# Attention product with the exponentials as stationary operand, and the second pass masked by GpSimd selects

## The edit

The product takes 128x128 blocks of the exponentials as weights and streams V past them: V is stored with 66 columns a head, of which column 64 is one, so that 65 columns give both the product (queries in partitions) and the sum. One (head, key block) item is one to four such matmuls, one item a step, 33 steps behind the scores and so 7 behind the exponentials; the ring of exponentials has 14 blocks, not 44. Mask matmuls stay in the first pass only; in the second, GpSimd sets the upper triangle of each diagonal block of exponentials to zero with a select. VectorE adds the constant to the sums, inverts and multiplies at each unit's end, ScalarE takes over the copy of the maxima rows into `QT`, and the normalized result goes to DRAM in bf16. The FFN stage loads it with one transposing DMA a tile; the multiplication there on GpSimd is gone. The loop has 36 steps behind the last scores in place of 90.

```diff
-    u_scr = dscr("u_scr", [SEQ, NST, 128, NPAIR, 128], F32)
-    den_scr = dscr("den_scr", [SEQ, 8, 4, NPAIR, 256], F32)
-    r_scr = dscr("r_scr", [SEQ, NST, 2, NPAIR, 128], F32)
+    a_scr = dscr("a_scr", [SEQ, NST, 128, E], BF16)
...
-    V = sb("V", [128, NST * E], BF16, att)
+    V = sb("V", [128, NST * H * VW], BF16, att)
...
+                    vown.count(vector.memset(V3[:, :, DH:DH + 1], 1.0))
...
-    NPT = 44
-    LE, LX, LP, LT = 26, 18, 48, 6
+
...
+    NPT = 14
+    LE, LX, LP, LT = 26, 18, 33, 6
     NMAIN = 80 * NPAIR
...
-    NSTEP = NMAIN + LP + 42
+    NSTEP = NMAIN + LP + 3
...
-                        start=True, stop=(j < 4 * Q))
-                    if j >= 4 * Q:
-                        mm = tensor.matmul(
-                            out=bank(2 + n % 2, off + 128, off),
-                            lhsT=c_mask[:], rhs=c_ident[:], start=False,
-                            stop=True)
+                        start=True, stop=True)
                     mm.then_inc(e_ps, 1)
...
-                def product(p, Q, j):
-                    B = 4 * (NPAIR * s + p) + Q
-                    off = max(0, 128 * (j - 4 * Q))
-                    tensor.wait_ge(
-                        e_exp, NMAIN * s + 80 * p + e_pos[(Q, 1, j)] + 1)
+
+
+                def product(n, p, Q, hd, j):
+                    tensor.wait_ge(e_exp, n + 1)
+                    if j >= 4 * Q:
+                        tensor.wait_ge(e_cut, 32 * (NPAIR * s + p) + 8 * Q
+                                       + 4 * hd + j - 4 * Q + 1)
                     if j == 0:
-                        need(tensor, u_sb, B)
-                    for hd in range(2):
-                        a = E * j + 64 * (2 * p + hd)
+                        need(tensor, o_sb,
+                             8 * (NPAIR * s + p) + 2 * Q + hd - 1)
+                    for t in range(max(0, j - 4 * Q), 4):
                         mm = tensor.matmul(
-                            out=S[64 * hd:64 * hd + 64,
-                                  512 * 6 + off:512 * 7],
-                            lhsT=V[:, a:a + 64], rhs=pt(p, Q, hd, j, off),
-                            start=(j == 0), stop=(j == 4 * Q + 3))
-                    mm.then_inc(p_done, 1)
-
-                def sums(p, Q, jj):
-                    B = 4 * (NPAIR * s + p) + Q
-                    tensor.wait_ge(
-                        e_exp,
-                        NMAIN * s + 80 * p + e_pos[(Q, 1, 2 * jj + 1)] + 1)
-                    if jj == 0:
-                        need(tensor, d_sb, B)
-                    if Q == 0 and jj == 0:
-                        for hd in range(2):
-                            tensor.matmul(
-                                out=S[64 + 32 * hd:96 + 32 * hd,
-                                      512 * 7:512 * 8],
-                                lhsT=c_zero32[:], rhs=pt(p, Q, hd, 0),
-                                start=True, stop=False)
-                    for e in range(2):
-                        j = 2 * jj + e
-                        off = max(0, 128 * (j - 4 * Q))
-                        for hd in range(2):
-                            r = 64 * e + 32 * hd
-                            mm = tensor.matmul(
-                                out=S[r:r + 32, 512 * 7 + off:512 * 8],
-                                lhsT=c_one32[:], rhs=pt(p, Q, hd, j, off),
-                                start=(jj == 0 and not (Q == 0 and e == 1)),
-                                stop=(jj == 2 * Q + 1))
+                            out=S[:, 512 * (6 + hd) + 65 * t:
+                                  512 * (6 + hd) + 65 * t + 65],
+                            lhsT=pt(p, Q, hd, j, 128 * t, 128 * t + 128),
+                            rhs=V3[:, H * j + 2 * p + hd, 0:65],
+                            start=(j == 0 and t == 0), stop=(j == 4 * Q + 3))
                     mm.then_inc(p_done, 1)
...
-                    if at and at[1] in p_step:
-                        Q, kind, j = p_items[p_step[at[1]]]
-                        if kind == "sums":
-                            sums(at[0], Q, j)
-                        else:
-                            product(at[0], Q, j)
+                    if at:
+                        product(NMAIN * s + x - LP, at[0], *e_items[at[1]])
...
+                def normalize(n, p, Q, hd):
+
+                    U = 8 * (NPAIR * s + p) + 2 * Q + hd
+                    h = 2 * p + hd
+                    o3 = S[:, 512 * (6 + hd):512 * (6 + hd) + 260].rearrange(
+                        "q (i e) -> q i e", i=4)
+                    vector.wait_ge(p_done, n + 1)
+                    need(vector, o_sb, U - 1)
+                    vector.tensor_scalar(
+                        out=den[U % 2][:, 0:4].unsqueeze(2),
+                        in0=o3[:, :, 64:65],
+                        scalar1=c16[:, h:h + 1], scalar2=None,
+                        op0=ALU.add).then_inc(o_den, 1)
+                    vector.wait_ge(o_den, U + 1)
+                    vector.reciprocal(den[U % 2][:, 4:8],
+                                      den[U % 2][:, 0:4]).then_inc(o_rec, 1)
+                    vector.wait_ge(o_rec, U + 1)
+                    need(vector, o_out[U % 2], 16 * (U // 2))
+                    vector.tensor_tensor(
+                        oS[U % 2][:].rearrange("q (i e) -> q i e", i=4),
+                        o3[:, :, 0:64],
+                        den[U % 2][:, 4:8].unsqueeze(2).to_broadcast(
+                            [128, 4, 64]), ALU.mult).then_inc(o_sb, 1)
...
-                    at = stream(x, LT + 1)
-                    if at and at[1] in unit_end:
-                        P = NPAIR * s + at[0]
-                        Q, hd = unit_end[at[1]]
-                        vector.wait_ge(m_tp, 8 * P + 2 * Q + hd + 1)
-                        vector.tensor_copy(
-                            out=QT[P % 2][hd][96:128, 512 * Q:512 * (Q + 1)],
-                            in_=S[96:128, 2048:2560]).then_inc(m_row, 1)
...
-                    if at and at[1] in product_end:
-                        Q = product_end[at[1]]
-                        B = 4 * (NPAIR * s + at[0]) + Q
-                        vector.wait_ge(
-                            p_done, 60 * (NPAIR * s + at[0])
-                            + p_pos[(Q, "product", 4 * Q + 3)] + 1)
-                        need(vector, u_out[B % 2], 16 * (B // 2))
-                        vector.tensor_copy(out=uS[B % 2][:],
-                                           in_=bank(6)).then_inc(u_sb, 1)
...
+                    if at and at[1] in e_end:
+                        normalize(NMAIN * s + x - LP - 1, at[0],
+                                  *e_end[at[1]])
...
-                    old = 80 * p + e_pos[(Q, hd, j)] - NPT
-                    if old >= 0:
-                        op, pos = divmod(old, 80)
-                        oQ, _, oj = e_items[pos]
-                        scalar.wait_ge(
-                            p_done, 60 * (NPAIR * s + op)
-                            + p_pos[(oQ, "product", oj)] + 1)
+                    if n - NPT >= NMAIN * s:
+                        scalar.wait_ge(p_done, n - NPT + 1)
...
+                    at = stream(x, LT + 1)
+                    if at and at[1] in unit_end:
+                        P = NPAIR * s + at[0]
+                        Q, hd = unit_end[at[1]]
+                        scalar.wait_ge(m_tp, 8 * P + 2 * Q + hd + 1)
+                        scalar.copy(
+                            out=QT[P % 2][hd][96:128, 512 * Q:512 * (Q + 1)],
+                            in_=S[96:128, 2048:2560]).then_inc(m_row, 1)
...
-                    if at and at[1] in sums_end:
-                        Q = sums_end[at[1]]
-                        B = 4 * (NPAIR * s + at[0]) + Q
-                        scalar.wait_ge(
-                            p_done, 60 * (NPAIR * s + at[0])
-                            + p_pos[(Q, "sums", 2 * Q + 1)] + 1)
-                        need(scalar, d_out[B % 2], 16 * (B // 2))
-                        scalar.copy(out=dS[B % 2][:],
-                                    in_=bank(7)).then_inc(d_sb, 1)
...
+                    at = stream(x, LE + 1)
+                    if at and e_items[at[1]][2] >= 4 * e_items[at[1]][0]:
+                        Q, hd, j = e_items[at[1]]
+                        off = 128 * (j - 4 * Q)
+                        gpsimd.wait_ge(e_exp, NMAIN * s + x - LE)
+                        gpsimd.affine_select(
+                            out=pt(at[0], Q, hd, j, off, off + 128),
+                            in_=pt(at[0], Q, hd, j, off, off + 128),
+                            pattern=[[1, 128]], compare_op=ALU.is_ge,
+                            fill=0.0, base=0,
+                            channel_multiplier=-1).then_inc(e_cut, 1)
+                        cuts += 1
                     at = projected(x, LX + 2)
...
-                need(sync, f_aT, t - 1)
-                sync.dma_start(
```

(120 more changed lines are left out.)

9 lines of the change are left out of this document (removed).

## What the kernel has to compute

```python
scores = jnp.einsum('bhqd,bhkd->bhqk', q, k) * scale
scores = jnp.where(causal[None, None], scores, -jnp.inf)
m = jnp.max(scores, axis=-1, keepdims=True)
exp_scores = jnp.exp(scores - m)
denom = jnp.sum(exp_scores, axis=-1, keepdims=True)
C = jnp.exp(lobo_log).reshape(1, H, 1, 1)
attn = exp_scores / (denom + C)
y = jnp.einsum('bhqk,bhkd->bhqd', attn, v)
...
x = x + y @ Wo      # then layernorm, and the feed-forward block
```

## Baseline

| quantity | before |
|---|---|
| time, median of 3 runs | 3158.66 us |
| profiled execution: time; span of its slowest core | 3158.57 us; 3157.0 us |
| granted TensorE clock, mean over the span | 0.966 to 0.968 on all cores |
| TensorE matmul busy (PE) | 2864.3 us, 91% |
| weight loads busy (PEld) | 1181.8 us, 37% |
| VectorE (DVE) | 1939.8 us, 61% |
| ScalarE (ACT) | 1223.7 us, 39% |
| GpSimd (POOL) | 650.8 us, 21% |

### One profiled run, no edit

The page is one execution under the profiler, slowest core; times in us unless marked ns, Lnnn a source line. Parts: engine busy times, 40 slices in busy tenths (PEclk is TensorE's granted clock), DMA queues, the critical chain, the costliest instruction groups (busy, mean ns, idle before and its releaser), DMA issues. The chain is left out here.

```text
span 3157.0 us, 52373 instructions; the slowest of 8 cores (3147.6 to 3157.0 us)
## 1 busy us (share of the span) xinstructions
PE 2864.3 (91%) x15010; PEld 1181.8 (37%) x15010; DVE 1939.8 (61%) x3111; ACT 1223.7 (39%) x2062; POOL 650.8 (21%) x1060
## 2 busy tenths in 40 slices
PE   2789999999478999999938999999999999999997
PEld 0233333333123333333313444444444444444443
DVE  5377777777337777777715556556555655655552
ACT  1257777777225777777722111111111111111110
POOL 1333333331024555554300000000000000000000
PEclk9889999999788999999969999999999999999998
DMA  8443333323624444443562233233323323332321
GB/s 228 126 121 108 108 105 99 105 92 95 164 60 128 127 128 123 126 125 115 155 202 63 62 85 78 58 87 76 78 64 84 77 59 86 77 76 65 84 57 47
DMA packets 335312, 315.76 MB, mean 100 GB/s; under 512 B 213056, under 2 KB 286400, under 8 KB 334016
## 3 DMA queue, kind: packets, MB, share of 16 engines
q1 hardware_dynamic: 335040, 312.41, 36.8%
HBM read 212.99 MB, written 49.02 MB: 83 GB/s over the span
## 5 line engine op out<-in xcount | busy, mean ns | idle before, releaser
L903 DVE TENSOR_REDUCE nmx<-S 128x1 f32<-128x512 f32 (+3 forms) x1280 | 766.0, 609 | 276.1 <-PE S L770 156.7
L954 ACT ACTIVATE PT<-S 128x512 bf16<-128x512 f32 (+3 forms) x1280 | 665.5, 531 | 329.3 <-PE S L786 156.3
L1244 ACT ACTIVATE gates<-psG,fg 128x1024 f32<-128x1024 f32 x128 | 142.6, 1114 | 928.4 <-PE psG L1193 928.0
L770 PE MATMUL S<-KT,QT 96*128 96x512 bf16 (+3 forms) x1280 | 460.0, 360 | 35.8 <-DVE nmx L903 27.1
L1193 PE MATMUL psG<-w8g,xqT 128*128 128x512 fp8e4 x2048 | 464.3, 380 | 25.1 <-DMA xqT<-xq 13.4
L786 PE MATMUL S<-QT,KT 128*128 128x512 bf16 (+3 forms) x1280 | 445.3, 348 | 39.6 <-ACT PT L954 37.7
L1193 PE MATMUL psU<-w8u,xqT 128*128 128x512 fp8e4 x2048 | 464.5, 380 | 15.4 <-DVE gup L1304 15.4
L1211 PE MATMUL psD<-w8d,gqT 128*128 128x512 fp8e4 x2048 | 449.6, 380 | 13.0 <-DMA gqT<-gupq 13.0
L1304 DVE TENSOR_TENSOR gup<-psU,gates 128x1024 f32<-128x1024 f32 x128 | 156.5, 1223 | 405.1 <-PE psU L1193 405.1
L243 PE MATMUL S<-w8g,w8u 128*128 128x512 bf16 x1024 | 370.4, 380 | 6.4 <-DVE qtmp L258 6.4
L1225 POOL TENSOR_TENSOR aT<-uT,rT 128x1024 bf16<-128x1024 f32 x32 | 78.9, 2465 | 1343.1 <-DMA rT<-r_scr 1343.1
(11 more groups left out here) (103 smaller groups left out, 2812.8 us busy)
## 6 DMA issues: line engine op xcount, KB each, us to landing
wr<-wgT SPq DMA_DIRECT2D x64, 512.0 KB, 4.4
wr<-wuT SPq DMA_DIRECT2D x64, 512.0 KB, 4.2
wr<-wdT SPq DMA_DIRECT2D x64, 512.0 KB, 3.9
xb<-x SPq DMA_DIRECT2D x32, 512.0 KB, 5.4
w8u<-wqp SPq DMA_DIRECT2D x16, 1024.0 KB, 8.3
u_scr<-uS SPq DMA_DIRECT2D x64, 256.0 KB, 2.5
uT<-u_scr SPq DMA_DIRECT2D x32, 512.0 KB, 4.4
rT<-r_scr SPq DMA_DIRECT2D x64, 256.0 KB, 6.0
```

The costliest lines, as they stand in the source:

```text
L770: mm = tensor.matmul(out=bank(n % 2, w), lhsT=QT[P % 2][hd][0:96, 128 * i:128 * i + 128], rhs=KT[P % 2][hd][0:96, 512 * c:512 * c + w], st ...
L903: vector.tensor_reduce(out=nmx[U % 2][:, a:a + 1], in_=bank(n % 2, w), axis=AX.X, op=ALU.max, negate=True).then_inc(m_max, 1)
L954: scalar.activation(out=pt(p, Q, hd, j, off), in_=bank(2 + n % 2, 512, off), func=AF.Exp).then_inc(e_exp, 1)
L1244: scalar.activation(out=gates[u % 2][:], in_=psG[:], func=AF.Silu, scale=fg[:, t:t + 1]).then_inc(f_gate, 1)
```

## Expected

TensorE was taken to bound the attention loop: 110 to 145 us saved over 16 pairs, 20 to 30 us lost to bursts and late selects, about 10 regained at the tail, FFN hardly moving; predicted 3035 us, between 2965 and 3110.

## On the chip

New time over old: 0.9753, so faster.

The kernel took 3084.15 us (median of 4 runs, 3082.98 to 3086.37) against 3157.91 us (median of 4, one run more than above): ratio 0.9753, 95% interval 0.9712 to 0.9794, or 74 us less.

What follows compares the result with a forecast made beforehand.

Steps and rivals of the forecast that it cites:

- The bound: Attention loop: TensorE sets the pace, busy 198 of 200 us, so the sum is one of starts on TensorE.
- What is removed: TensorE, per head pair: 40 products at 0.38 and 20 sums at 0.28, 21 us; 32 mask matmuls, 2 us.
- What is added: TensorE, per head pair: 272 matmuls of 65 columns with new weights, 0.05 to 0.06 each, 14 to 16 us.
- The way in which the time was to end slower: Weight loads not hidden behind 65 columns: 0.10 us a matmul, 27 us, about 3225 us; slower by over 1%: chance 0.08.
- The term that failed: waits: Attention loops: two-bank bursts of VectorE and ScalarE, and GpSimd's late selects at times, give back 20 to 30 us.
- GpSimd's select: Attention loops: GpSimd, in order and with long evictions, may at times bring a select late; within the 20 to 30 us.
- 110 to 145 us gained: TensorE in attention: net 7 to 9 us of 80 saved for each of 16 pairs.
- 10 back: Loop end: the shorter tail gives 10 us or so back, as a gain.

## Afterwards

### Why the prediction was right in direction and range, and too high in the gain

**The main cause.** The forecast was 3035 us (2965 to 3110); measured were 3084 us, 74 us less than before where 123 were forecast. The gain has one main source: in the product with 128x128 blocks of exponentials as weights, the four 65-column matmuls of an item take 0.12 us, weight loads hidden, where an old product cost 0.42 us, half of it for the switch to narrow weights and back. Together with the mask matmuls that left the second pass (13 us a loop) this took 103 us off TensorE's own work in the first attention loop and 102 in the second. What came through was 44 and 14 us, since TensorE was then ahead of the other engines: its waits grew from about 30 us a loop to 88 in the first and 120 in the second. Shorter loop ends gave 15 us, and the FFN stage 4; no run took these apart.

**The bound.** That TensorE set the pace before was right: from 400 to 600 us it was busy for 198 us and waited 1.5 us for VectorE. The Trainium skill says under "TensorEngine Tiling (Array Packing)", Key Properties, that changing the tiling mode drains TensorE; the trace is in line with it, since the switch part of a loop fell from about 125 to 64 us when the 64- and 32-column weights of product and sums went.

**What is removed.** The prediction counted 23 us for a head pair. From the two traces it is about 21: the net gain of 12.8 (102 us over 8 pairs), and the new product's 8.

**What is added, mis-sized.** The prediction priced a product matmul at 0.05 to 0.06 us from short matmuls with 128 columns, 14 to 16 us for the 272 of a pair. Behind a long matmul they start 0.03 us apart, some 8 us for a pair. So TensorE's net gain was 12.8 us of 80 for a pair, not 7 to 9. The price of the prediction is that of a long run: at the first loop's end, where 26 of these matmuls follow one another, they start 0.056 us apart. The Trainium skill, "TensorE: Matmul & The Clock Gate", Back-to-back issue gap, gives about 81 ns for a pair of weight load and 128-column matmul; here 65 columns took 30 ns in fours and 56 ns in the run of 26, and masks of 128 columns about 60 ns, and the measurement decides. The way in which the time was to end slower, 0.10 us for each of these matmuls, did not come near.

**The term that failed: waits.** Each pass has two banks of PSUM, so TensorE stops when the engine behind it is two blocks late. That bursts of VectorE and ScalarE would therefore give some of the gain back was the right mechanism, but 20 to 30 us were taken off and it was 146. The prediction compared averages: VectorE and ScalarE at 0.75 us a step, TensorE at 0.90. But a bank comes free by the longest burst, not the average. In both loops ScalarE also works on pieces of the FFN weights, between exponentials and in order. In the first it sums their absolute values, 1.05 us a piece: with these cut to 16 of 1024 columns the first loop took 553 us and not 582, the second stayed at 612. In the second loop ScalarE turns each piece into signs and waits, in order, for GpSimd's rounding of it: with the sign taken 8 steps behind the rounding instead of 3, the second loop took 577 us and not 613, and the whole kernel 3044.6 us. That wait, 24 us in 500, is most of the difference between the two loops: 39 us of TensorE's waits lie behind the 22 signs that stood waiting. The waits also brought the clock down, to 1.2 GHz for 44 us of the second loop; with the later signs it was 24 us, and some 8 of the 36 us gained are this.

**Luck.** The range held partly by luck: TensorE's gain was 60 to 95 us larger than forecast, and the waits took some 120 us more, so that two errors nearly cancelled. Nor is 3035 the middle of the prediction's own terms: 110 to 145 us gained, 20 to 30 off and 10 back make 3024 to 3069, with the middle near 3046.

**GpSimd's select.** The prediction said that it might come late at the product. It hardly did: TensorE's waits before products were 1 us in the first loop and 6 in the second, and a lag of 22 steps between exponentials and product instead of 7 gained nothing (3095 and 3100 us). The cost came another way round, through ScalarE, and only in part by the selects: with mask matmuls in their place ScalarE still waited 17 us for the rounding where it had waited 24, and the kernel took 3075 to 3077 us, no slower. With later signs in both, the selects were worth some 13 us (ratio 0.9636 with selects, 0.968 with mask matmuls, intervals that just touch).

**What moved between VectorE and ScalarE.** The copy of the maxima rows went to ScalarE. With it back on VectorE the waits for exponentials in the first loop fell from 53 to 21 us and those for row maxima rose from 29 to 71, the first loop took 594 us and not 582, and the kernel 3094 to 3112 us: a burst of 0.6 us hurts on either engine.

Open is the rest of the waits: 59 us in the first loop without the long pieces, before row scores mostly. By the trace they go with VectorE's queue of projection, normalization and maxima; no run took one of these away. Open is also what holds GpSimd's rounding up when the selects are gone.

### What to carry to other kernels

When the engine that sets the pace gets much less to do (here a sixth), ask not for the mean load of the next engines but for the longest burst on each between two hand-overs, and for each in-order wait that makes one engine's lateness another's; two buffers did not hide bursts of one microsecond here, at steps of 0.9 us. Side work that shares an in-order engine with the critical stream should be waited for several steps after it is due: moving one wait from 3 to 8 steps was worth more than half of what the whole change was. A product with one narrow operand is cheap with the wide, changing operand as weights, as long as a long matmul just ahead hides its loads: 30 ns a matmul here, and 56 ns in a run of 26 without one.

### What the runs showed of the hardware

Weight loads of 128x128 for 65 columns cost no visible time behind a 512-column matmul: L756 has a mean load of 98 ns on the profile, and yet four matmuls with a load each take 0.12 us, 30 ns each. In a run of 26 at the first loop's end the starts are 56 ns apart, 1.39 us from the first to the last, at the same 2.4 GHz:

```profile
761.94 1.58 PE L756 MATMUL S<-V,PT 128*128 128x65 bf16 x26
```

The granted clock fell at waits. The second loop after the change has six waits of 2.2 to 2.7 us, and around each the clock goes to half (1.2 GHz), for 3.4 to 6.8 us. After TensorE had waited 2.72 us for an exponential, the granted clock was 0.97 in the 4 us around the wait's end and 0.60 in the next 4 us, in which matmuls of 512 columns started 0.42 us apart (1.2 GHz) and not 0.21 (2.4 GHz):

```profile
1180.00:1184.00 4.00, 1.34 (x7) 0.61 (x7) 1.15 (x3) 2.80 (x5) 1.63 (x5) 0.97 0.23 49
1184.00:1188.00 4.00, 4.00 (x25) 1.78 (x25) 3.22 (x8) 1.35 (x4) 3.26 (x8) 0.60 0.42 131
```

```profile
1182.66 0.32 PE L721 MATMUL S<-QT,KT 128*128 128x384 bf16 x1 [2.72 <-ACT PT L864]
...
1186.00 0.63 PE L721 MATMUL S<-QT,KT 128*128 128x512 bf16 x1
1186.42 0.63 PE L206 MATMUL S<-w8g,w8u 128*128 128x512 bf16 x1
```

At the second loop's end, before and after the change alike, the eight loads of FFN weights hold SyncE's queue for some 32 us (two of them below, of the kernel after), the weight piece behind them is late, GpSimd, ScalarE and TensorE wait in turn, TensorE for 27.3 us (27.5 before). It is larger than any single wait in the loops and was not touched by the change.

```profile
1510.72 5.64 SPq L608 DMA_DIRECT2D w8u<-w_scr  x1
1516.41 5.26 SPq L608 DMA_DIRECT2D w8g<-w_scr  x1
```

```profile
PE S L721 <- ACT PT L864: 31.8, 14, 27.3
...
POOL wr L968 <- DMA wr<-wdT: 27.3, 1, 27.3
ACT w8o L897 <- POOL wr L968: 26.3, 1, 26.3
```
